# Expert rows in slots of 512, 256 and 128, and another order of work in the last attention phase

## The edit

- Expert rows lie in 8 slots of 512 rows, 16 of 256 and 16 of 128. A period of six steps has one slot of 512 (two steps of 256), and then 128, 256, 128, 256. The two steps of a 512 slot share one load of weights: 40 loads and splits of weights instead of 48, and again 32 steps of 256 rows and 16 of 128.
- VectorE works out the places with three kinds of slots instead of two. The loops over steps are unrolled by 12, with 6 steps ahead of them and 6 behind.
- In the last attention phase, queries are projected and split two heads ahead, into two buffers in turn; the normalised probabilities have two buffers; VectorE interleaves the lo parts of the head before with the masks of this one, row block by row block.
- In all phases ScalarE scales the sums of two row blocks in one small operation, and VectorE takes their reciprocals in one, without the separate scaling.

```diff
-LARGE, SMALL = B * S * TOPE // STEP, E_
-STEPS = LARGE + SMALL
-assert LARGE == 2 * SMALL and STEPS % 6 == 0
-ROWS_ = LARGE * STEP + SMALL * P
+QUADS, PAIRS, SINGLES = E_ // 2, E_, E_
+ROWS_ = (4 * QUADS + 2 * PAIRS + SINGLES) * P
+assert ROWS_ // P >= B * S * TOPE // P + E_ - 1
+PERIODS, PER_STEPS, PER_LOADS = E_ // 2, 6, 5
+STEPS, LOADS = PERIODS * PER_STEPS, PERIODS * PER_LOADS
+LOAD_OF = (0, 0, 1, 2, 3, 4)
+BEGINS, ENDS = (0, 2, 3, 4, 5), (1, 2, 3, 4, 5)
...
+        def pn_of(u, last):
+
+            return idx[:].bitcast(F16).rearrange("p (a n) -> p a n", a=2) if last and u else pn
+
+        def pn_free(eng, part, g, u, last, seen):
+
+            if not last:
+                if isinstance(g, int) and g == 0:
+                    return
+                eng.wait_ge(turned[1 - u][part], turns(g - 1, 1 - u))
+            elif isinstance(g, int) and g == H * (B - 1):
+                eng.wait_ge(turned[1][part], turns(g - 1, 1))
+            elif isinstance(g, int) and g == H * (B - 1) + 1:
+                eng.wait_ge(s["mask_ok"], B)
+            else:
+                eng.wait_ge(turned[u][part], turns(g - 2, u))
+            eng.sem_inc(s[seen])
...
                 def norm(h, u, b=b):
                     g = H * b + h
                     for i, t in enumerate(ROWS):
-                        pool.wait_ge(s["rec_ok"], 4 * g + i + 1)
-                        if i == 0 and not (isinstance(g, int) and g == 0):
-                            pool.wait_ge(turned[1 - u][HI], turns(g - 1, 1 - u))
-                        pool.sem_inc(s["pseen"])
-                        pool.tensor_scalar(pn[:, HI, span(t)], probs[:, span(t)], erec[:, t:t + 1], SP_,
+                        if i % 2 == 0:
+                            pool.wait_ge(s["rec_ok"], 2 * g + i // 2 + 1)
+                            pool.sem_inc(s["pseen"])
+                        if i == 0:
+                            pn_free(pool, HI, g, u, b == B - 1, "pseen")
+                        pool.tensor_scalar(pn_of(u, b == B - 1)[:, HI, span(t)], probs[:, span(t)], erecS[:, i:i + 1], 1.0,
                                            ALU.mult, ALU.mult).then_inc(s["pn_hi"], 1)
...
                 def exps(h, bs=bs):
                     for i, t in enumerate(ROWS):
                         act.wait_ge(s["sm_ok"], 4 * (H * bs + h) + i + 1)
                         act.activation(probs[:, span(t)], probs[:, span(t)], ACT.Exp, scale=-1.0,
-                                       bias=nmx[:, t:t + 1], accum_out=esum[:, t:t + 1]).then_inc(s["exp_ok"], 1)
+                                       bias=nmx[:, t:t + 1], accum_out=esum[:, i:i + 1]).then_inc(s["exp_ok"], 1)
+                        if i % 2:
+                            act.wait_ge(s["exp_ok"], 4 * (H * bs + h) + i + 1)
+                            act.activation(esumS[:, i - 1:i + 1], esum[:, i - 1:i + 1], ACT.Copy, scale=1.0 / SP_).then_inc(s["sum_ok"], 1)
...
                 def last_body(h, u, bs=bs, o_hi=o_hi, q_hi=q_hi, exps=exps):
                     gs = H * bs + h
                     if isinstance(h, int) and h == 0:
-                        q_hi(0)
+                        q_hi(0, 0)
+                        q_hi(1, 1)
                     exps(h)
-                    if not (isinstance(h, int) and h == H - 1):
-                        q_hi(h + 1)
+                    if not (isinstance(h, int) and h >= H - 2):
+                        q_hi(h + 2, u)
...
-                def p_lo(g, u):
-
-                    for i, t in enumerate(ROWS):
+                def p_lo(g, u, rows=range(TT), last=not do_idx):
+
+                    for i in rows:
+                        t = ROWS[i]
                         dve.wait_ge(s["pn_hi"], 4 * g + i + 1)
                         if i == 0:
-                            dve.wait_ge(s["recs_ok"], g + 1)
-                            if not (isinstance(g, int) and g == 0):
-                                dve.wait_ge(turned[1 - u][LO], turns(g - 1, 1 - u))
                             dve.sem_inc(s["seen"])
-                        dve.scalar_tensor_tensor(out=pn[:, LO, span(t)], in0=probs[:, span(t)], scalar=erecS[:, t:t + 1],
-                                                 in1=pn[:, HI, span(t)], op0=ALU.mult, op1=ALU.subtract).then_inc(s["pn_lo"], 1)
+                            pn_free(dve, LO, g, u, last, "seen")
+                        pn_ = pn_of(u, last)
+                        dve.scalar_tensor_tensor(out=pn_[:, LO, span(t)], in0=probs[:, span(t)], scalar=erecS[:, i:i + 1],
+                                                 in1=pn_[:, HI, span(t)], op0=ALU.mult, op1=ALU.subtract).then_inc(s["pn_lo"], 1)
...
+                def rec(gs, n):
+                    dve.wait_ge(s["sum_ok"], 2 * gs + n + 1)
+                    dve.reciprocal(erecS[:, 2 * n:2 * n + 2], esumS[:, 2 * n:2 * n + 2]).then_inc(s["rec_ok"], 1)
+
+                def top(gs, i, bs=bs):
+                    t = ROWS[i]
+                    W(dve, s["pn_lo"], 4 * (gs - 1) + i + 1)
+                    dve.wait_ge(s["score_mm"], 4 * gs + settled(i))
+                    dve.sem_inc(s["seen"])
+                    dve.wait_ge(s["mask_ok"], bs + 1)
+                    dve.tensor_tensor_reduce(probs[:, span(t)], SB[i], mask[:, span(t)],
+                                             -SCALE, 3e38, ALU.add, ALU.min, nmx[:, t:t + 1]).then_inc(s["sm_ok"], 1)
+
                 def softmax(h, bs=bs):
 
                     gs = H * bs + h
-
-                    def rec(i):
-                        t = ROWS[i]
-                        dve.wait_ge(s["exp_ok"], 4 * gs + i + 1)
-                        dve.reciprocal(erec[:, t:t + 1], esum[:, t:t + 1]).then_inc(s["rec_ok"], 1)
-
-                    for i, t in enumerate(ROWS):
-                        if i == 0:
-                            W(dve, s["pn_lo"], 4 * gs)
-                        dve.wait_ge(s["score_mm"], 4 * gs + settled(i))
-                        dve.sem_inc(s["seen"])
-                        dve.wait_ge(s["mask_ok"], bs + 1)
-                        dve.tensor_tensor_reduce(probs[:, span(t)], SB[i], mask[:, span(t)],
-                                                 -SCALE, 3e38, ALU.add, ALU.min, nmx[:, t:t + 1]).then_inc(s["sm_ok"], 1)
-                        if i >= 2:
-                            rec(i - 2)
-                    rec(2)
-                    rec(3)
-                    dve.wait_ge(s["rec_ok"], 4 * gs + 4)
-                    dve.sem_inc(s["seen"])
-                    dve.tensor_scalar(erecS[:], erec[:], SP_, None, ALU.mult).then_inc(s["recs_ok"], 1)
+                    for i in range(TT):
+                        top(gs, i)
+                    rec(gs, 0)
+                    rec(gs, 1)
...
-                def last_body(h, u, bs=bs, p_lo=p_lo, o_lo=o_lo, q_lo=q_lo, softmax=softmax):
+                def last_body(h, u, bs=bs, p_lo=p_lo, o_lo=o_lo, q_lo=q_lo, top=top, rec=rec):
+
                     gs = H * bs + h
-                    if isinstance(h, int) and h == 0:
-                        q_lo(0)
+                    prev = not (isinstance(h, int) and h == 0)
+                    if not prev:
+                        q_lo(0, 0)
+                        q_lo(1, 1)
                     else:
-                        p_lo(gs - 1, 1 - u)
-                    softmax(h)
-                    if not (isinstance(h, int) and h == H - 1):
-                        q_lo(h + 1)
+                        p_lo(gs - 1, 1 - u, (0, 1))
+                    top(gs, 0)
+                    if prev:
+                        p_lo(gs - 1, 1 - u, (2,))
+                    top(gs, 1)
+                    if prev:
+                        p_lo(gs - 1, 1 - u, (3,))
+                    top(gs, 2)
+                    rec(gs, 0)
+                    top(gs, 3)
+                    if not (isinstance(h, int) and h >= H - 2):
+                        q_lo(h + 2, u)
                     if late(h):
                         o_lo(h - 2, gs - 2)
+                    rec(gs, 1)
...
-                def q_project(h, bs=bs):
-
-                    project(PJ[1], wq, h, hT[:, bs % 2]).then_inc(s["q_mm"], 1)
-
-                def scores(h, bs=bs):
+                def q_project(h, u=1, bs=bs):
+
+                    if bs == B - 1:
+                        W(pe, s["q_lo"], H * bs + h - 1)
+                    project(PJ[u], wq, h, hT[:, bs % 2]).then_inc(s["q_mm"], 1)
...
-                        q_project(0)
-                    scores(h)
-                    if not (isinstance(h, int) and h == H - 1):
-                        q_project(h + 1)
+                        q_project(0, 0)
+                        q_project(1, 1)
+                    scores(h, QB[u][1])
+                    if not (isinstance(h, int) and h >= H - 2):
+                        q_project(h + 2, u)
...
         def all_steps(eng, body):
 
-
-            def some(i, k, r, n):
-                for d in range(n):
```

(168 more changed lines are left out.)

150 lines of the change are left out of this document (76 added, 74 removed).

## The program it belongs to

```python
h = _layernorm(x) * (1 + ca) + sa
# index attention picks 64 keys per query, then 16 heads of 128 with one shared key and value
qi = hadamard((x @ wq_idx).reshape(B, S, Hi, Di)); ki = hadamard(x @ wk_idx); iw = x @ w_iw
I = einsum('bth,bhts->bts', iw, relu(einsum('bthd,bsd->bhts', qi, ki)))   # causal, top 64
scores = einsum('bthd,btkd->bhtk', q, k_sel) * hd ** (-0.5)
o = einsum('bhtk,btkd->bthd', softmax(scores), v_sel)
x = x + ga * (o.reshape(B, S, H * hd) @ wo)
h = _layernorm(x) * (1 + cb) + sb
# 16 experts of inner width 352, the best 4 of each token, and a shared expert of width 1408
topk_w, topk_ids = top_k(softmax(h @ gate_w.T), 4)
acc += (silu_and_mul(h @ w13_e.T) @ w2_e.T) * coef        # for each expert e
x = x + gb * (acc + silu_and_mul(h @ shared_gate_up.T) @ shared_down.T * sigmoid(h @ sgate.T))
```

## The kernel as it stood

| what | value |
|---|---|
| median of three runs | 1961.72 us |
| time of the profiled execution | 1967.05 us |
| span of its trace | 1965.3 us |
| TensorE busy (PE) | 1811.9 us, 92% |
| VectorE busy (DVE) | 1418.7 us, 72% |
| ScalarE busy (ACT) | 910.7 us, 46% |
| GpSimd busy (POOL) | 454.4 us, 23% |
| DMA | 326.92 MB, mean 166 GB/s |

### One profiled run, no edit

The page is one execution under the profiler, slowest core; times in us unless marked ns, Lnnn a source line. Parts: engine busy times, 40 slices in busy tenths (PEclk is TensorE's granted clock), DMA queues, the critical chain, the costliest instruction groups (busy, mean ns, idle before and its releaser), DMA issues. The chain is left out here.

```text
span 1965.3 us, 41512 instructions
## 1 busy us (share of the span) xinstructions
PE 1811.9 (92%) x13408; PEld 1128.5 (57%) x13408; DVE 1418.7 (72%) x3092; ACT 910.7 (46%) x1767; POOL 454.4 (23%) x610
## 2 busy tenths in 40 slices
PE   6897899989999999978877999999999999999995
PEld 5453466546654565545534444687878787874442
DVE  4688788778878888978636454677777777767776
ACT  4543555245541555334323333556666666653331
POOL 0000122011110122012202740233333233316530
PEclk9997999999999999999997999999999999999998
DMA  9175433133321433244413854688788878857755
GB/s 358 44 289 181 106 75 63 21 97 67 67 53 57 75 62 63 49 102 90 71 53 118 313 186 150 211 287 290 279 280 288 291 278 281 287 196 249 252 190 181
DMA packets 260570, 326.92 MB, mean 166 GB/s; under 512 B 177544, under 2 KB 179080, under 8 KB 253328
## 3 DMA queue, kind: packets, MB, share of 16 engines
q1 hardware_dynamic: 236432, 185.47, 33.2%
q0 software_dynamic: 24064, 140.52, 20.1%
HBM read 216.87 MB, written 67.13 MB: 145 GB/s over the span
## 5 line engine op out<-in xcount | busy, mean ns | idle before, releaser
L1806 PE MATMUL fb<-tiles,wp 128*128 128x256 f16 (+3 forms) x3456 | 331.4, 255 | 12.8 <-DVE rhf L1609 11.0
L399 POOL TENSOR_SCALAR pn<-probs,erec 128x512 f16<-128x512 f32 (+3 forms) x256 | 131.3, 532 | 830.4 <-DVE erec L751 825.2
L1806 PEld LDWEIGHTS fb<-tiles,wp 128*128 128x128 f16 (+1 forms) x3456 | 298.4, 106 | 40.9 <-DVE rhf L1609 17.9
L1746 PE MATMUL fb<-wide,wp 128*128 128x512 f16 x1056 | 239.3, 384 | 4.8 <-DVE wp L1536 4.8
L1536 DVE SCALAR_TENSOR_TENSOR wp<-raw,wp 128x2816 f16<-128x2816 f32 (+1 forms) x92 | 203.1, 2207 | 51.2 <-ACT wp L1337 51.2
L511 ACT ACTIVATE probs<-probs,nmx 128x512 f32<-128x512 f32 (+3 forms) x256 | 140.6, 550 | 134.5 <-DVE nmx L759 134.3
L831 PE MATMUL PJ<-hT,wide 128*128 128x512 f16 x768 | 183.1, 383 | 0.0
L1746 PEld LDWEIGHTS fb<-wide,wp 128*128 128x128 f16 x1056 | 104.1, 99 | 132.7 <-issue 6.3
L831 PE MATMUL PJ<-hT,wq 128*128 128x512 f16 x768 | 177.9, 382 | 2.3 <-ACT rl L435 2.3
L1337 ACT ACTIVATE wp<-raw 128x2816 f16<-128x2816 f32 (+1 forms) x92 | 167.6, 1822 | 12.1 <-DMA raw<-in_w13s 12.1
L1822 PE MATMUL fb<-wp,rhp 128*128 128x512 f16 (+3 forms) x864 | 165.3, 346 | 3.5 <-DVE wp L1541 3.5
(11 more groups left out here) (229 smaller groups left out, 2754.8 us busy)
## 6 DMA issues: line engine op xcount, KB each, us to landing
raw<-in_w13s SPq DMA_DIRECT2D x44, 512.0 KB, 4.2
sorted_scratch<-xr SPq DMA_DIRECT2D x20, 1024.0 KB, 13.0
tiles<-sorted_scratch SPq DMA_DIRECT2D x32, 512.0 KB, 4.2
expert_scratch<-yb SPq DMA_DIRECT2D x32, 512.0 KB, 3.4
raw<-in_w2s SPq DMA_DIRECT2D x44, 256.0 KB, 2.8
wo<-in_wmod SPq DMA_DIRECT2D x6, 1024.0 KB, 10.4
xt<-in_x SPq DMA_DIRECT2D x20, 256.0 KB, 3.6
oT<-in_wqi SPq DMA_DIRECT2D x4, 1024.0 KB, 8.9
```

Source lines behind the costliest of these rows:

```text
L399: pool.tensor_scalar(pn[:, HI, span(t)], probs[:, span(t)], erec[:, t:t + 1], SP_, ALU.mult, ALU.mult).then_inc(s["pn_hi"], 1)
L1746: ins = pe.matmul(bank[slot][:], wp13[:, wslot_, a, a0:a0 + P], hT[:, c, k, blk(b)], start=(i == 0), stop=(i == 11))
L1806: ins = pe.matmul(HB[ct][0:m, g, 0:w], wp13[:, u, a, a0:a0 + m], xT[:, u, c * KT + k, 0:w], start=(n == 0), stop=(n == 11))
```

## Timing with the edit

Change in run time: -0.46%.

The kernel after takes 1959.04 us (median of 11 runs), the kernel before 1966.39 us (also 11 runs). The ratio is 0.9954, with a 95% interval of 0.9940 to 0.9967: faster by about 9 us (6 to 12) by the ratio; the two medians lie 7.4 us apart. The profiled execution took 1959.04 us with a span of 1957.3 us; before, these were 1967.05 and 1965.3 us.

A forecast was written before the change was run, and what follows sets the result against it. The prediction gave each place its own limit: VectorE and TensorE waiting for each other in attention, TensorE's work in experts, a VectorE chain for positions. Minus 10, minus 5, plus 4 gave 1951 us, range 1940 to 1962 (eight chances in ten).

The forecast's parts named there:

- +4 us for the places: Positions, rank matmuls to VectorE's last maxima: some 14 more small dependent VectorE operations at about 0.3 us, plus 4 us in full.
- The failed step in the experts: Expert phase: TensorE's 13 waits fit 128-row steps too short to hide VectorE's two splits; half now follow split-free steps, minus 5 us.
- The failed step in attention: Last attention phase: some 18 us of TensorE idle; removing query-split and whole-buffer waits recovers a good half, minus 10 us.
- strongest way to the other side: VectorE's GpSimd waits and extra ScalarE sums eat attention's gain, positions cost 5 us, alternating short steps still stall: 1967 us.

## Looking back

### Why the forecast time held, and its terms did not

The forecast was 1951 us, 1940 to 1962, as the sum of -10 us in the last attention phase, -5 us in the expert steps and +4 us for the places, counted from the 1961.72 us of three runs. The kernel took 1959 us, about 9 us less than before, where eleven runs of the kernel before gave 1966.39. By the two traces the three terms were -2 (attention, and about 0 in two more traces of the same attention code), -14 (experts) and +7 (places). That the total came out near is luck: the misses went against each other.

**The main cause: eight loads and splits of expert weights fewer, -14 us.** The expert steps went from 525.88 to 511.70 us. With only these eight put back, in the new order of steps, they took 527.79 us and the kernel 1975.29 us. With the expert part of the change alone the kernel took 1956.11 us, 0.9962 of before. Over all traces the steps took 510.6 to 511.8 us with 40 loads (four traces) and 525.7 to 527.8 us with 48 (three).

**The failed step in the experts: the reason for TensorE's waits.** The forecast read 10.2 us of TensorE's waits for the gated product as a step of 128 rows that is too short to hide VectorE's two splits, of which the new order cures half. The waits did lie behind the short steps, in front of the gate and up work of the next step of 256 rows, but their cause was a matter of rate. In 460 us of these steps VectorE was busy for 334.1 us and waited 126.3 us for ScalarE's hi parts, together the whole stretch, while ScalarE was busy for 287.2 and waited 171.7 us, only for VectorE. This pair set the pace; TensorE, at 449.0 us busy, needed a little less, and stood waiting about 0.8 us once in three steps (14 waits, 11.0 us over the whole stretch). With a sixth of the expert weight splits gone, the pair needs 429.8 of 460 us; TensorE is then busy for 459.5 us and all 14 waits are gone. The new order without the fewer loads had 16.2 us of waits where the kernel before had 14.5 (the last steps' included), so it cures none: six steps take 65.5 us before, 65.6 in the new order with 48 loads, and 63.7 with 40. Of the 14.2 us, 11.0 are these waits; most of the rest is TensorE's busy time in the steps, 508.7 us against 511.4 for the same 4944 matmuls, and why that is less stays open.

The Trainium skill (Perfetto Trace Analysis, "Identifying the Most-Contended Engine") takes the engine of the highest occupancy for the bottleneck, and for TensorE goes by MFU, the share of its peak, or by the busy time of its weight loads, and not by that of its matmuls. This trace differs: by its weight loads TensorE comes first (367 of 460 us, 80%), before VectorE (73%) and ScalarE (62%), but VectorE and ScalarE together limited the steps. The margin was small: TensorE's matmuls filled 449 of the 460 us, and it was the limit as soon as the pair had less to do. What the Trainium skill says next on that page ("Optimization Strategy"), to look at the gaps and what releases them, does find it here: the gaps are those 14 waits for VectorE.

**The failed step in attention: half of TensorE's idle time.** The forecast saw, rightly, that scores waited for the query split (16 waits, 21.0 us) and that this would go (2.4 us at the first head are left). But it took the idle time as the cost of this one wait. VectorE and ScalarE work in a fixed order, and the next wait of each comes up when the first is moved. In the kernel after, scores wait for the maxima (13 waits, 13.3 us). VectorE, which makes them, has less to do but waits more: 17.1 us from 870 to 940 us, before 10.3, and 16.1 of them for query hi (up to 1.46 us a head), which ScalarE does only behind its exponents and sums. The period of a head went from 7.20 to 7.02 us, where TensorE's own work (scores, projection, values) is 1.64 + 2.59 + 1.84 us, about 6.1. The change also lets the heads run ahead: in the kernel after, the last scores of the phase start 107.46 us behind the first projection, before 114.54. But at the end nothing is left to project, and TensorE waits 4.16 us for the transposed probabilities and then works at a lower clock, so of 7 us 2.3 are left. In the two other traces with this attention code the heads ran ahead by 5.3 and 4.6 us, and nothing was left: the phase took 177.57 and 177.92 us, with the code of before 177.80 and 177.73. With the attention part alone the kernel took 1.0011 of before (0.9993 to 1.0029): nothing that can be measured.

Two runs tried to find the wait that holds the period. With ScalarE's query hi ahead of the exponents a head took 7.21 us and the kernel 1969.51 us, so that wait by itself is not it. With two of VectorE's lo parts moved to places where ScalarE is done, a head took 6.82 us, the phase 171.96 us and the kernel 1954.15 us, 0.9942 of before (0.9926 to 0.9959). What holds the last 0.7 us above TensorE's own work stays open. That VectorE would wait for GpSimd in each row block, the forecast's strongest way to the other side, is not seen: in the kernel after, GpSimd is in none of the waits listed for VectorE in the heads of 870 to 940 us, and the operation behind GpSimd's has only five waits there, 1.0 us in all, whose releaser the trace does not name.

**The places: the chain was sized well, what stands behind it was not counted.** The forecast had 14 more small VectorE operations at 0.3 us, +4 us; by the trace there are 15 more (37 against 22), and from the rank matmuls to the maxima it was +4.3 us (11.03 against 6.71). But up to the first expert matmul it was +7.0 us, and +5.8 with the expert part alone. While VectorE does the places, TensorE stands idle longer (5.85 us for the row copies, 1.54 before) and then takes 3.60 us for 32 row transposes, before 1.51 + 0.62 us, at a lower clock (granted 0.81 from 1050 to 1075 us, before 0.88), which puts the first scatter off by another 1.2 us. Of the other 1.4 us, 0.65 lie ahead of the end of the rank matmuls, and the rest behind the first scatter.

### What to carry to other kernels

Do not judge an engine by its busy share alone: add its busy time to its waits for one other engine. Where the two make up the whole stretch, and the other engine waits for nothing but the first, that pair sets the rate, and less work for it counts until the next engine is the limit (here TensorE, after 14 us). When one wait in a ring of engines in fixed order is taken away, look in each engine's order for what stands next, before its idle time is counted as gain. A chain that is made longer also costs what stands idle behind it.

### What the hardware showed

That the clock takes a part of the gain at the end of a phase had not been expected. TensorE's timeline of the kernel after at the end of the attention phase:

```profile
955.13 1.84 PE L977 MATMUL OB<-pT,vv 128*128 128x128 f16 x30 [1.31 <-DMA pT<-idx]
961.12 3.36 PE L977 MATMUL OB<-pT,vv 128*128 128x128 f16 x30 [4.16 <-DMA pT<-pn]
964.28 2.55 PE L1048 MATMUL SC<-wo,oT 128*128 128x512 f16 x6
```

and of the kernel before:

```profile
964.54 1.85 PE L938 MATMUL OB<-pT,vv 128*128 128x128 f16 x30 [3.42 <-DVE oT L734]
966.23 1.46 PE L1006 MATMUL SC<-wo,oT 128*128 128x512 f16 x6
```

The same 30 matmuls take 3.36 us behind the wait of 4.16 us, and 1.84 us ahead of it: close to twice, so the clock fell from its level of 2.4 GHz to that of 1.2. The six matmuls behind them took 2.55 us, before 1.46. Together this is 2.6 us, as much as the phase gained. The granted clock from 950 to 975 us was 0.86, and 1.00 before. In the kernel before, the wait there was 3.42 us and the clock stayed. The length of that one wait does not decide it: with the attention part alone, 30 such matmuls behind a wait of 2.28 us took 2.78 us. The other such place is behind the places, where the kernel after shows this on TensorE's timeline:

```profile
1066.58 3.60 PE L1798 MATMUL fb<-id,wide 128*128 128x128 f16 x32 [5.85 <-DVE racc L1520]
```

Earlier in the same kernel, at 1049 us, 32 such transposes took 2.02 us. Before, the wait was shorter:

```profile
1062.48 1.51 PE L1720 MATMUL fb<-id,wide 128*128 128x128 f16 x24 [1.54 <-DVE racc L1458]
```

The Trainium skill (TensorE: Matmul & The Clock Gate, "Part 1: The HAM clock gate") has the clock go by how busy TensorE has lately been, between the same two levels; the trace agrees, with 1.84 and 3.36 us on the two sides of one wait, at a granted clock of 1.00 up to 950 us and 0.86 from 950 to 975 us.
